# A two-block gated transformer layer on 8 cores: softmax denominators in four column strips, the low-rank mixing split around the turns, the means' product moved, gates on GpSimd, and the last sums reordered

## Chip, cores and metric

One Trainium2 chip, all 8 cores. Each core works on two of the sixteen batch rows and writes its own part of the output; the cores exchange nothing. The metric is the device time in microseconds (us) of the slowest core. Engines are called TensorE (PE in the profile, PEld for its weight loads), VectorE (DVE), ScalarE (ACT), GpSimd (POOL) and SyncE (SP, which here only issues DMAs).

## What is computed

`x` is (16, 64, 512) float32, `ctx` has the same shape. Four residual steps follow each other, each behind a layer norm over the last axis:

```python
x = x + tanh(g_xattn[0]) * cross_attention_over_time(layernorm(x), ctx)   # softmax over 512 keys, head size 64
x = x + tanh(g_ffn[0])   * (layernorm(x) @ kernel + bias + low-rank terms) # gate-mixed A, B and shared A, B, rank 32
x = x + tanh(g_xattn[1]) * channel_attention(layernorm(x), ctx, ctx)       # 8 heads of 64 columns, softmax over 64 channels
x = x + tanh(g_ffn[1])   * (layernorm(x) @ dequantised int8 weight.T + bias)
```

In the first step queries and keys both come from `ctx` and the values from `x`. The low-rank A and B of the second step are sums over 16 experts weighted by a row of `gate`. In the third step the heads are slices of the time axis and the attention runs over the 64 channels of a batch row. In the fourth the weights are int8 times one scale for each block of 64.

## The kernel before

A core holds its two batch rows as one tile of 128 partitions (2 x 64 channels) by 512 columns of time. Everything fits on the chip; each input is loaded once. The program is written out by hand, engine by engine, in one block for each engine; an engine executes its list in order, and every dependence between engines is a semaphore wait in that list. So the order around the change is the order of the code lines, and nothing else.

SyncE issues the loads in one queue (lines 265 to 278): packed weights a, x, packed weights b, bv0, four parts of the experts' A and B (`lora_ab`, 512 KB each), x transposed (`xt_in`), the kernel, and then what the later steps need.

**First step.** TensorE starts on dummy matmuls of constants (`keep_warm`, line 413; the second argument is the bank, the third the columns), then makes projected queries (line 433), natural scores (`natural`, line 438) from which VectorE takes row maxima (`maximum`, line 703), turns these into rows (`max_row`, line 444), the values (line 499), and transposed scores (`transposed`, line 451), which ScalarE takes the exponential of (`exponentials`, line 327). `weighted_values` (line 466) multiplies them with the values. VectorE sums the exponentials of the four key chunks (`sum_pair`, `sum_all`, lines 721 and 726, tiles pair_sum and prob_sum), and `denominators` (line 473) sums those over partitions on TensorE: four weight loads of 128x128 sums for one column of ones each, for each batch row. The product of the means with the value weights (line 507) stands between the transposed scores of the two batch rows; VectorE makes `bv0_g` of it (bv_g in the profile), and GpSimd adds that to xt (`xbt`, line 907). ScalarE copies the numerator out of its bank (`num`, line 343), TensorE turns it (line 523), VectorE inverts the denominators (`rec`, line 738) and forms x after the first step, transposed, in eight instructions (`x1t`, line 744).

**Second step.** TensorE mixes the experts (line 530): four parts of 128 expert rows, each for four column strips of 32, sixteen matmuls of 128x32 by 256 columns. ScalarE copies the B rows and VectorE the A rows (`a_rows`, line 748). TensorE turns x1t back (line 542) for VectorE's statistics (line 756) and for the residual, multiplies x1t with the kernel in two column halves (`under_kernel`, line 534), turns the A rows (line 549), which VectorE copies to `a_t` (line 758), and makes z and the correction for the mean. VectorE dequantises two of the four chunks of the last weight (w, line 752), GpSimd the two others, GpSimd also sums the kernel's rows (`kern_half`, `kern_sum`). Then VectorE adds the two column halves of the residual (x2, line 778).

**Third step.** The layer norm's factor is folded into the query weights: VectorE scales them by the inverse root (`wq1_s`, line 785, wq_s in the profile), ScalarE makes x2 less its mean, negated (line 377), and TensorE multiplies (line 596). The query bias is added to chunks 0 and 1 by a matmul of ones with the bias ahead of the products (line 587) and a copy on ScalarE (line 379), and to chunks 2 and 3 by VectorE (line 791). Behind that come scores (`scores`, line 601), softmax, `mix_heads` (line 624), which multiplies the probabilities with the output weights, and `head_outputs` (line 632). On GpSimd `weight_low` (line 915, tile w1_lo, w_lo in the profile) makes low parts of the last weight, one before and three after the third inverse root (`inverse_root`, line 869); TensorE sums their columns (line 621).

**Fourth step.** x3 is turned, split into a high and a low part, and multiplied with high and low weights (line 659) in two column halves. VectorE forms y3c (line 858, shift times column sums plus bias and residual) and x4 (line 862) of one half and then of the other; each half of x4 is stored as soon as it is there.

## Time and profile before

| | us |
|---|---|
| three runs | 54.87, 56.47, 58.02; median 56.47 |
| the profiled execution, slowest core | 54.53 |
| its span on that core (core 3), first to last instruction | 52.7 |
| spans of all cores | 49.6 to 52.7 |
| busy on core 3: TensorE | 45.9 |
| VectorE | 34.4 |
| ScalarE | 25.3 |
| GpSimd | 24.6 |

The profile records every instruction of each engine of the slowest core with start and duration, and the same for the other cores. A busy time is a sum of durations; it doesn't say whether anybody waited for the work. Matmuls overlap each other in the records, so TensorE's busy time is no measure of how full it is. "The chain" is the work that ended last, followed back from the last instruction through whatever released each step. A float32 matmul stands in the records as two passes, so sixteen matmuls are 32 records. Names of tiles have their numbers left out (x1t is the tile of that name, but w is w1, q is q1, bv_g is bv0_g). An edit inside a stretch that the chain doesn't pass through can leave the time as it is.

### The profile page before, as it was taken

How to read it: one execution, taken by the hardware profiler on the slowest of the kernel's cores; microseconds unless marked ns; L12 is line 12 of the kernel's file. 1: busy time of each engine (PE TensorE's matmuls, PEld its weight loads, DVE VectorE, ACT ScalarE, POOL GpSimd, SP SyncE). 2: the span in 40 equal slices, each digit the busy share in tenths (PEclk: the TensorE clock that was granted, in tenths of full speed). 3: DMA queues.
4: the chain of work that ended last, by engine and by line, in shares of the span. 5: the costliest groups of instructions: out<-in, count | busy, mean ns of one | idle time of the engine just before them, and what ended most of it. 6: DMA issues, size and time to landing. Idle time of an engine off the chain costs nothing.

```text
span 52.7 us, 926 instructions; the slowest of 8 cores (49.6 to 52.7 us)
## 1 busy us (share of the span) xinstructions
PE 45.9 (87%) x342; PEld 29.6 (56%) x342; DVE 34.4 (65%) x73; ACT 25.3 (48%) x55; POOL 24.6 (47%) x31
## 2 busy tenths in 40 slices
PE   4998999999989899999999999995999899996000
PEld 2335437639768328286567488821786696895000
DVE  2403982999619999608768999949575807997200
ACT  1907249955798930075193279660559351400000
POOL 5801804799207409995003996559960004820000
PEclk9999999999999999999999999999999999999975
DMA  0479988999999999996200000000000000000320
GB/s 0 98 265 266 274 192 149 214 323 308 224 357 317 261 289 338 306 357 277 93 31 0 0 0 0 6 0 0 0 0 12 6 0 0 0 0 0 122 82 8
DMA packets 2965, 6.82 MB, mean 129 GB/s; under 512 B 816, under 2 KB 1392, under 8 KB 2704
## 3 DMA queue, kind: packets, MB, share of 16 engines
q1 hardware_dynamic: 2672, 6.36, 41.4%
q10 hardware_dynamic: 288, 0.39, 2.4%
q8 instruction: 3, 0.05, 0.4%
q14 instruction: 2, 0.02, 0.1%
HBM read 6.49 MB, written 0.26 MB: 128 GB/s over the span
## 4 chain that ended last, share of the span: by engine, by line
PE 53%; DVE 20%; ACT 7%; DMA 7%; issue 3%; POOL 1%; DVEq 0%
PE banks L470 7%; DMA pack_a<-in_pack_a 7%; DVE w L752 6%; PE banks L441 5%; PE banks L659 5%; ACT prob L330 4%; PE banks L477 4%; PE banks L433 4%; PE banks L530 4%; PE banks L628 3%; PE banks L416 3%; PE banks L636 3%; DVE wq_s L785 2%; ACT prob L388 2%; PE banks L455 2%
## 5 line engine op out<-in xcount | busy, mean ns | idle before, releaser
L416 PE MATMUL banks<-const-bfloat16-1.0 128*128 128x512 bf16 (+1 forms) x16 | 6.2, 502 | 0.8 <-PEq L1003 0.8
L871 POOL TENSOR_TENSOR rstd<-var_eps,neg_half 128x1 f32<-128x1 f32 x4 | 2.2, 556 | 7.0 <-DVE var_eps L688 7.0
L705 DVE TENSOR_REDUCE neg_max<-banks 128x2 f32<-128x1024 f32 x4 | 4.6, 1217 | 1.2 <-PE banks L441 1.2
L918 POOL TENSOR_TENSOR w_lo<-w,w_hi 128x512 fp32r<-128x512 f32 x4 | 5.0, 1272 | 0.4 <-ACT w_hi L363 0.4
L535 PE MATMUL banks<-kern,x1t 128*128 128x256 f32 x16 | 4.5, 392 | 0.0
L330 ACT ACTIVATE prob<-banks 128x1024 f32<-128x1024 f32 (+1 forms) x5 | 4.1, 854 | 0.6 <-PE banks L456 0.6
L911 POOL TENSOR_TENSOR kern_half<-kern 128x512 f32<-128x512 f32 x2 | 3.3, 1650 | 2.1 <-DMA kern<-in_kern 2.1
L416 PEld LDWEIGHTS banks<-const-bfloat16-1.0 128*128 128x128 bf16 x16 | 1.9, 128 | 4.0 <-issue 4.0
L470 PE MATMUL banks<-prob,v 128*64 128x512 f32 x16 | 3.9, 605 | 0.2 <-ACT prob L330 0.2
L937 POOL TENSOR_TENSOR y<-x,bias_g 128x256 f32<-128x256 f32 x2 | 1.4, 728 | 5.1 <-DVE x L830 5.1
L724 DVE TENSOR_TENSOR pair_sum<-prob 128x512 f32<-128x512 f32 x4 | 3.6, 917 | 0.1
L455 PE MATMUL banks<-qa,ca 128*128 128x512 f32 x8 | 3.4, 430 | 0.1
L441 PE MATMUL banks<-ca,qa 128*128 128x512 f32 x8 | 3.2, 557 | 0.0
L456 PE MATMUL banks<-qb,cb 128*128 128x512 f32 x8 | 3.1, 392 | 0.0
L892 POOL TENSOR_TENSOR qb<-q_full,qa 64x512 fp32r<-64x512 f32 x2 | 2.6, 1280 | 1.1 <-ACT q_full L304 1.1
L752 DVE TENSOR_TENSOR w<-q_words,q_scale 128x512 f32<-128x512 int8 x2 | 3.0, 1560 | 0.0
L535 PEld LDWEIGHTS banks<-kern,x1t 128*128 128x128 f32 x16 | 2.7, 190 | 0.5 <-issue 0.2
L924 POOL TENSOR_TENSOR w<-q_f,q_scale 128x512 f32<-128x512 f32 x2 | 2.9, 1492 | 0.0
L477 PEld LDWEIGHTS banks<-ones,prob_sum 128*128 128x128 f32 x16 | 1.9, 191 | 1.6 <-issue 0.8
L907 POOL TENSOR_TENSOR xbt<-xt_in,bv_g 128x512 f32<-128x512 f32 x1 | 1.6, 1593 | 2.7 <-DVE bv_g L718 2.7
L343 ACT ACTIVATE num<-banks 128x512 f32<-128x512 f32 x1 | 0.6, 597 | 3.9 <-PE banks L470 3.9
L887 POOL TENSOR_TENSOR cb<-ctx,ca 64x512 fp32r<-64x512 f32 x1 | 1.3, 1257 | 2.6 <-ACT ca L293 2.6
(139 smaller groups left out, 107.4 us busy)
## 6 DMA issues: line engine op xcount, KB each, us to landing
lora_ab<-in_lora_ab SPq DMA_DIRECT2D x4, 512.0 KB, 9.1
kern<-in_kern SPq DMA_DIRECT2D x1, 1024.0 KB, 13.6
q_scale<-in_q_scale SPq DMA_DIRECT2D x1, 1024.0 KB, 16.5
bias_rows<-in_bias_rows SPq DMA_DIRECT2D x1, 512.0 KB, 13.4
pack_c<-in_pack_c SPq DMA_DIRECT2D x1, 321.0 KB, 13.8
ctx<-in_ctx ACTq DMA_DIRECT2D x1, 256.0 KB, 3.5
x_in<-in_x SPq DMA_DIRECT2D x1, 256.0 KB, 3.4
xt_in<-in_xt SPq DMA_DIRECT2D x1, 256.0 KB, 10.8
```

The costliest lines, as they stand in the source:

```text
L330: A(prob[:, b, 2 * g + j.start:2 * g + j.stop, :], pair(b, g)[:, j, :], ACT.Exp).then_inc(exp_done, 1)
L416: mm(bank[b][:, 0:width], idle_stationary, idle_moving[:, 0:width], start=True, stop=True)
L441: last = mm(pair(b, g)[:, j, :], qa[:, b, cols(2 * g + j)], ca[:, b, :], start=True, stop=True)
L455: mm(pair(b, g)[:, j, :], ca[:, b, cols(c)], qa[:, b, :], start=True, stop=False)
L470: last = mm(bank[0][rows(b), :], v0[:, c, b, :], prob[:, b, c, :], start=(c == 0), stop=(c == KC - 1))
L477: last = mm(bank[5][:, PB * k + b:PB * k + b + 1], prob_sum[:, b, cols(k)], ones[:, 0:1], start=True, stop=True)
L535: return mm(f0_part[h], x1t[:, k, :], kern[:, k, FFN_PART[h]], start=(k == 0), stop=False)
L705: v.tensor_reduce(neg_max[:, b, 2 * g:2 * g + 2], pair(b, g)[:], AX.X, ALU.max, negate=True).then_inc(max_done, 1)
L724: v.tensor_tensor(pair_sum[:, b, g, :], prob[:, b, 2 * g, :], prob[:, b, 2 * g + 1, :], ALU.add).then_inc(pair_sum_done, 1)
L752: v.tensor_tensor(w1[:, k, :], q8[:, k, :], q_scale[:, k, :], ALU.mult).then_inc(w1_dve_done, 1)
L911: g.tensor_tensor(kern_half[:, i, :], kern[:, 2 * i, :], kern[:, 2 * i + 1, :], ALU.add).then_inc(kern_added, 1)
L918: g.tensor_tensor(w1_lo[:, k, :], w1[:, k, :], w1_hi[:, k, :].bitcast(F32), ALU.subtract).then_inc(w1_lo_done, 1)
```

## The change

- `denominators` makes, for each batch row, two strips of 32 equal rows by 256 columns (ones of 32 columns as weights, the sums moving) in place of four one-column products. Both batch rows' denominators now stand behind all eight weighted values. ScalarE copies the four strips (`den`), and two small matmuls pick and turn one row of each strip, behind the turns of num; the reciprocal waits for these.
- The mixing of the experts is split: parts 0 and 1 ahead of the turns of num, parts 2 and 3 behind the denominators' turns. The turns of x1t are split too, two ahead of the first two matmuls under the kernel and two behind.
- The copy of the A rows moves from VectorE to ScalarE, ahead of the dequantising copies there; on VectorE a_t is copied ahead of the statistics.
- The product of the means is made where one of two dummies stood, ahead of the first row of maxima, into bank 1. ScalarE copies it negated (`u_neg`), and VectorE's bv0_g reads that copy. Two dummies of 256 columns are added at the program's start.
- xt is loaded ahead of the last two parts of the experts.
- GpSimd waits for the second prob_sum before `kern_half`, and for `wq1_s` before the three later `weight_low`.
- The query bias matmul is gone; VectorE adds the bias to both halves, and a second dummy stands in the matmul's place.
- `mix_heads` alternates the two batch rows for each head.
- The two y3c stand ahead of the two x4.

```diff
-            for i in range(LORA_PARTS):
+            for i in range(2):
                 sp.dma_start(lora_ab[:, i, :], a["lora_ab"][:, i, :]).then_inc(lora_in[i], 16)
             sp.dma_start(xt_in[:], a["xt"]).then_inc(xt_inn, 16)
+            for i in range(2, LORA_PARTS):
+                sp.dma_start(lora_ab[:, i, :], a["lora_ab"][:, i, :]).then_inc(lora_in[i], 16)
...
+            act.wait_ge(u_ready, 1)
+            A(u_neg[:], bank[1][:, 0:P], ACT.Copy, scale=-1.0).then_inc(u_done, 1)
             shift_row(0)
...
+            act.wait_ge(den_ready, 1)
+            A(den[:], bank[5][:, 0:T // 2], ACT.Copy).then_inc(den_done, 1)
+            act.wait_ge(mix_ready, 1)
+            A(a_rows[:], bank[3][0:LROWS, 0:T // 2], ACT.Copy).then_inc(a_rows_done, 1)
...
-            act.wait_ge(q1_ready, 1)
-            A(flat(q1[:, 0:2, :]), q1_half[0], ACT.Copy).then_inc(q1_low_done, 1)
...
-            keep_warm(2, 0, T // 2)
+            keep_warm(4, 0, T // 2)
...
-                for k in range(KC):
-                    last = mm(bank[5][:, PB * k + b:PB * k + b + 1], prob_sum[:, b, cols(k)], ones[:, 0:1], start=True, stop=True)
-                last.then_inc(den_ready, 1)
+                for h in range(2):
+                    strip = bank[5][R * (PB * b + h):R * (PB * b + h) + R, 0:T // 2]
+                    last = mm(strip, ones[:, 0:R], prob_sum[:, b, HALF[h]], start=True, stop=True)
+                return last
...
+            pe.wait_ge(den_done, 1)
+            strip_rows = ident.rearrange("p (s r) -> p s r", r=R)[:, :, 0]
+            for j in range(2):
+                last = mm(bank[5][:, 4 * j:4 * j + 4], den[:, cols(j)], strip_rows, start=True, stop=True)
+            last.then_inc(den_t_ready, 1)
+            mix_experts((2, 3)).then_inc(mix_ready, 1)
...
-            pe.wait_ge(bq1_done, 1)
-            mm(q1_half[0].rearrange("p (c d) -> p c d", c=2), ones[0:1, :],
-               bq1_s[0:1, :].unsqueeze(1).broadcast_to([1, 2, P]), start=True, stop=False)
             pe.wait_ge(x2_done, 2)
-            keep_warm(1, 7)
+            keep_warm(2, 7)
...
-                for b in range(PB):
-                    for h in range(H // 2):
+                for h in range(H // 2):
+                    for b in range(PB):
...
+            pool.wait_ge(prob_sum_done, 2)
             for i in range(2):
                 g.tensor_tensor(kern_half[:, i, :], kern[:, 2 * i, :], kern[:, 2 * i + 1, :], ALU.add).then_inc(kern_added, 1)
...
             inverse_root(2)
+            pool.wait_ge(wq1_done, 1)
             weight_low(1)
```

On TensorE, from the weighted values (out of prob and v) over the mixing (lora_ab) to z (a_t), the program before has:

```order
L470 MATMUL banks<-prob,v 64x512 x4
L477 MATMUL banks<-ones,prob_sum 128x1 x4
L470 MATMUL banks<-prob,v 64x512 x4
L477 MATMUL banks<-ones,prob_sum 128x1 x4
L523 MATMUL banks<-pack_b,num 128x128 x4
L530 MATMUL banks<-lora_ab,gate_select 32x256 x16
L542 MATMUL banks<-pack_b,x1t 128x128 x4
L535 MATMUL banks<-kern,x1t 128x256 x2
L549 MATMUL banks<-pack_b,a_rows 128x64 x2
```

and the changed one, at the same place:

```order
L477 MATMUL banks<-prob,v 64x512 x8
L485 MATMUL banks<-prob_sum,ones 32x256 x4
L533 MATMUL banks<-lora_ab,gate_select 32x256 x8
L542 MATMUL banks<-pack_b,num 128x128 x4
L547 MATMUL banks<-pack_b,den 128x4 x2
L533 MATMUL banks<-lora_ab,gate_select 32x256 x8
L561 MATMUL banks<-pack_b,x1t 128x128 x2
L552 MATMUL banks<-kern,x1t 128x256 x2
L561 MATMUL banks<-pack_b,x1t 128x128 x2
L571 MATMUL banks<-pack_b,a_rows 128x64 x2
```

The denominators shrink to four strips behind the values, half the mixing has moved ahead of the turns of num, and two matmuls on den are new.

On VectorE, between the reciprocal and the layer norm of the second step, the program before has:

```order
L738 RECIPROCAL rec<-banks 128x8
L744 SCALAR_TENSOR_TENSOR x1t<-banks,rec,xbt 128x64 x8
L748 COPY a_rows<-banks 64x256
L756 BN_STATS stats<-banks 128x6
L758 COPY a_t<-banks 128x2x2x32
L686 BN_AGGR mean_var<-stats 128x2
```

and the changed one:

```order
L757 RECIPROCAL rec<-banks 128x8
L763 SCALAR_TENSOR_TENSOR x1t<-banks,rec,xbt 128x64 x8
L767 COPY a_t<-banks 128x2x2x32
L776 BN_STATS stats<-banks 128x6
L705 BN_AGGR mean_var<-stats 128x2
```

The copy of the A rows has left the engine, and a_t and the statistics have changed places.

On VectorE's last rows, before (y3c and x are the two halves of the last sums):

```order
L853 TENSOR_SCALAR shift_g<-mean_var,rstd_g 128x1
L858 SCALAR_TENSOR_TENSOR y3c<-banks,shift_g,y 128x256
L862 SCALAR_TENSOR_TENSOR x<-banks,rstd_g,y3c 128x256
L858 SCALAR_TENSOR_TENSOR y3c<-banks,shift_g,y 128x256
L862 SCALAR_TENSOR_TENSOR x<-banks,rstd_g,y3c 128x256
```

The changed program has both y3c in a row and then both x.

## Rows read from the trace of the kernel before

**Rows 1.** Spans and mean granted TensorE clock of the cores, the slowest.

```profile
core 3: 52.7 us, clock 0.982
```

**Rows 2.** The chain, core 3, in order of time: start us, us, what.

```profile
17.96 1.94 PE banks L470 x8
...
22.75 0.98 PE banks L477 x8
...
24.22 1.86 PE banks L530 x32
...
26.68 0.87 PE banks L535 x4
...
29.55 2.95 DVE w L752 x2
...
35.43 1.29 DVE wq_s L785
...
36.76 1.16 PE banks L596 x8
...
41.20 1.70 PE banks L628 x29
...
43.54 0.70 PE banks L636 x16
```

**Rows 3.** Timeline, core 3, 19 to 29 us: start us, us, engine, line, what.

```profile
19.81 3.27 POOL L911 TENSOR_TENSOR kern_half<-kern 128x512 f32<-128x512 f32 x2 [2.06 <-DMA kern<-in_kern]
...
23.77 0.21 DVE L738 RECIPROCAL rec<-banks 128x8 f32<-128x8 f32 x1 [1.84 <-PE banks L477]
24.14 1.63 DVE L744 SCALAR_TENSOR_TENSOR x1t<-banks,rec,xbt 128x64 f32<-128x64 f32 x8 [0.17 <-PE banks L523]
...
26.71 0.70 DVE L756 BATCH_NORM_STATS2 stats<-banks 128x6 f32<-128x512 f32 x1
...
27.85 0.29 DVE L758 COPY a_t<-banks 128x128 f32<-128x128 f32 x1 [0.43 <-PE banks L549]
```

**Rows 4.** The page's costliest groups: ScalarE's copy of the numerator.

```profile
L343 ACT ACTIVATE num<-banks 128x512 f32<-128x512 f32 x1 | 0.6, 597 | 3.9 <-PE banks L470 3.9
```

**Rows 5.** Tile prob_sum, its writer: ns min/median/max, first and last start.

```profile
L728 DVE TENSOR_TENSOR prob_sum<-pair_sum x2: 691/1180/1668, 18.3 to 20.3; 128x512 f32<-128x512 f32 x2
```

**Rows 6.** Timeline, core 3, 28 to 39 us.

```profile
28.61 0.22 DVE L765 TENSOR_SCALAR bq_s<-pack_c 128x128 f32<-128x128 f32 x1
...
34.62 0.91 ACT L377 ACTIVATE x_neg<-x,mean_var 128x256 f32<-128x256 f32 x2 [0.74 <-DVE mean_var L686]
...
35.36 3.72 POOL L918 TENSOR_TENSOR w_lo<-w,w_hi 128x512 fp32r<-128x512 f32 x3
```

**Rows 7.** Timeline, core 3, from 46.9 us: the last sums.

```profile
46.95 0.48 DVE L858 SCALAR_TENSOR_TENSOR y3c<-banks,shift_g,y 128x256 f32<-128x256 f32 x1
...
47.74 0.48 DVE L862 SCALAR_TENSOR_TENSOR x<-banks,rstd_g,y3c 128x256 f32<-128x256 f32 x1 [0.30 <-PE banks L659]
...
48.65 0.48 DVE L862 SCALAR_TENSOR_TENSOR x<-banks,rstd_g,y3c 128x256 f32<-128x256 f32 x1
```

**Rows 8.** Timeline of TensorE, first 12 us: core 0, then core 3 from its first product.

```profile
0.78 3.57 PE L416 MATMUL banks<-const-bfloat16-1.0 128*128 128x512 bf16 x9 [0.78 <-PEq L1003]
4.14 0.53 PE L424 MATMUL banks<-pack_a 128*128 128x65 f32 x2
...
5.17 1.73 PE L433 MATMUL banks<-ctx,m_sb 64*65 64x256 f32 x8
...
10.20 0.60 PE L448 MATMUL banks<-pack_b,neg_max 128*1 128x128 f32 x4
...
4.61 0.66 PE L424 MATMUL banks<-pack_a 128*128 128x65 f32 x2 [0.26 <-DMA pack_a<-in_pack_a]
...
5.77 1.97 PE L433 MATMUL banks<-ctx,m_sb 64*65 64x256 f32 x8
...
11.46 0.60 PE L448 MATMUL banks<-pack_b,neg_max 128*1 128x128 f32 x4
```

More of the change, by code:

```diff
@@ L513, in _, with mix_experts @@
             weighted_values(1, 3)
+            weighted_values(2, 4)
+            weighted_values(3, 5).then_inc(num_ready, 1)
             pe.wait_ge(ones_done, 1)
             denominators(0)
-            weighted_values(2, 4)
-            weighted_values(3, 5).then_inc(num_ready, 1)
-            denominators(1)
+            denominators(1).then_inc(den_ready, 1)
+            def mix_experts(ks):
+                for k in ks:
+                    pe.wait_ge(lora_in[k], 16)
+                    for t in range(4):
+                        last = mm(bank[3][R * t:R * t + R, 0:T // 2], gate_select[:, k, :], lora_ab[:, k, cols(t, T // 2)],
+                                  start=(k == 0), stop=(k == LORA_PARTS - 1))
+                return last
+            pe.wait_ge(select_done, 1)
+            mix_experts((0, 1))
             pe.wait_ge(num_done, 1)
@@ L538, in under_lora, with turn_x1 @@
                 mm(f0_part[h], zt[:, 0:P], b_stack[:, FFN_PART[h]], start=False, stop=True).then_inc(f0_ready, 1)
-            for k in range(KC):
-                pe.wait_ge(x1t_done, PB * k + PB)
-                last = turn(bank[4][:, cols(k)], x1t[:, k, :], ident)
-            last.then_inc(x1_ready, 1)
+            def turn_x1(ks):
+                for k in ks:
+                    pe.wait_ge(x1t_done, PB * k + PB)
+                    last = turn(bank[4][:, cols(k)], x1t[:, k, :], ident)
+                return last
+            turn_x1((0, 1))
             pe.wait_ge(kern_in, 16)
@@ L546, in _ @@
             under_kernel(0, 1)
+            turn_x1((2, 3)).then_inc(x1_ready, 1)
             pe.wait_ge(a_rows_done, 1)
```

55 lines of the change are left out of this document (25 added, 30 removed).

## The prediction

> **What bounds the kernel now.** I read the cores first, then the chain of waits, then the timeline where the chain changes hands. The profiled execution took 54.53 us: a span of 52.7 us on core 3 [rows 1] and 1.8 us around it. The three runs have a median of 56.47 us (54.87 to 58.02), so this execution lies below all of them. I work in its microseconds and carry the share over to the median at the end. A measurement of this kernel tells about 2% from no change, which is 1.1 us here.
>
> The chain [rows 2] is to be read by engine. From 17.96 to about 27.8 it is TensorE without a gap: weighted values, denominators, turns, mixing, the first matmuls under the kernel. Then VectorE holds it: two dequantising products (2.95 us) stand ahead of the second residual, so whatever TensorE wins before 29.5 is worth only what VectorE's own queue wins. After that comes one short instruction with a long time: the scaling of the query weights, 1.29 us, and TensorE's projection starts right behind it at 36.76. Then small matmuls for the heads, then the last feed-forward. So three kinds of edit have to be told apart: those in TensorE's stretch ahead of VectorE's queue, those on the scaling, those at the end.
>
> **The collision with GpSimd (gate on the low weight parts).** wq_s, 128x128 from SBUF, takes 1.28 us; bq_s, the same shape of the same operation, takes 0.22 us with GpSimd nearly free [rows 6]. Under wq_s GpSimd runs three subtractions of 1.24 us each, the first from 35.36 to about 36.60, and wq_s ends right behind it, at 36.72. The change lets GpSimd begin them only when wq_s is done. I take 0.22 us for it: 1.28 - 0.22 = 1.06 less. What is late next: the negated x2 on ScalarE is there at 34.62 + 0.91 = 35.53, wq_s would be at 35.43 + 0.22 = 35.65, so it stays last and the projection starts at about 35.7 in place of 36.76. Term: -1.05. The ends: 0 (wq_s is slow by itself) and -1.06. The price to GpSimd: its three subtractions begin 0.3 us later and end at about 39.4, while their readers on TensorE (column sums ahead of the head mixing, which begins at 41.20 and would begin at 40.15) have 0.7 us to spare. Queued behind the gate stand only these three, y3 and the last inverse root, all needed after 43.
> The Trainium skill, SBUF, "Who interferes with whom", says that the pair of ports which VectorE and GpSimd share is an exclusive lock and that the loser is blocked for the other's whole instruction. By that rule the term is all of the 1.06; by a reading in which two engines merely share bandwidth the three subtractions would be stretched too, and the term would be about half. Their even 1.24 us and the end of wq_s right behind the first of them agree with the rule.
>
> **Denominators, turns, mixing (17.96 to 28.05).** Before: values from 17.96, denominators of one batch row (0.98), values, denominators of the other from 22.75 (0.98), turns, and the reciprocal at 23.77 [rows 2, 3]. After: the values end the first 0.98 sooner, at 22.75 - 0.98 = 21.77. Four strips of 32 columns by 256 are of the mixing's kind, sixteen of which take 1.86, so 0.12 each: 22.2. ScalarE's copies lie beside it: num's takes 0.60 for 512 columns [rows 4], so num is there at 22.4 and den (256 columns, about 0.4) at 22.8. Half the mixing (0.93) until 23.2, the four turns of num (0.5, their place in the chain between 22.75 + 0.98 and 24.22) until 23.7, two small matmuls on den with full weights at the price of the old denominators (0.98 for 4, so 0.5) until 24.2. The reciprocal starts at about 24.25, not 23.77, and the eight x1t (1.63) end at 26.15 in place of 25.77. So the eight old denominators are cheaper by 1.5 us on TensorE and yet x1t is 0.4 us later, since half the mixing and the new turns now stand ahead of the reciprocal.
> TensorE then: second half of the mixing until 25.15, two turns until 25.5, two matmuls under the kernel (0.87) until 26.4, the two other turns until 26.7, which is when VectorE's statistics begin now too (26.71) [rows 3]. The rows of A are copied by ScalarE long before; their turns end at 27.05. On VectorE a_t now goes first: 27.1 to 27.4, statistics (0.70) until 28.1, and the aggregate there, where it also stands now, behind a_t's 27.85 + 0.29. TensorE has won 0.7 us here, but VectorE's queue, which holds the chain until 36.7, starts where it did. Term: +0.05. Ends: +0.4 (x1t's delay passes through whole) and -0.4 (x1_ready comes earlier by the a_rows copy that VectorE no longer makes).
> The Trainium skill, TensorEngine Tiling (Array Packing), "Key Properties", says that a change of tiling mode drains TensorE. The change adds one pair of such switches (32 columns, 128, 32, 128). The chain's rows of the mixing and its neighbours join without a hole, so the rows price it at nothing to a few hundredths; by the rule alone the term would be worse by a drain twice, which still lies on TensorE's side, with 0.7 us of cover.
>
> **xt, query bias of layer 0, kern sums.** VectorE's bv_g waits for the means' product, which now stands behind half of the transposed scores; with it ahead of the first row of maxima bv_g waits for nothing, and xt is issued ahead of 1 MB of lora. So GpSimd's xbt ends sooner and the sums of the exponentials are no longer held. Now the second prob_sum takes 1.67 us while kern_half runs on GpSimd, the first 0.69 [rows 3, 5]; the gate on kern_half removes that. But the second sum is needed only when the values end (21.77), and ends at 20.3 + 1.67 = 22.0 even now. So the gate on kern_half pays for what the new order would otherwise lose (0.2), and little more. kern_sum ends by 25, used at 29.7. The product itself takes a dummy's place; ScalarE's copy of it lies between two waits. Term: 0, ends -0.3 and +0.1. Query bias of layer 1: low and high half both on VectorE, which is idle there; TensorE's dummy behind the projection ends after the low half, so scores start where they did. Term: 0, ends -0.05 and +0.1.
>
> **Head mixing.** Now four heads of one batch row follow each other in one 64x64 corner of the array: 32 passes take 1.70 us. The outputs, which alternate the corners as the mixing now will, take 0.70 for 16 [rows 2]. So 0.15 less per half; but the second half waits for its own normalised probabilities, so one of the two is lost. Term: -0.1, ends 0 and -0.3.
>
> **End.** y3c of the second half moves ahead of x4 of the first. Now: y3c 46.95 to 47.43, x4 at 47.74, y3c, x4 at 48.65 to 49.13 [rows 7]. After: both y3c until 47.9, x4 at 47.93 and at 48.42 to 48.9. The first store starts 0.2 later, the last 0.2 sooner, and the last ends the program. Term: -0.2, ends 0 and -0.25.
>
> **The dummies at the start.** Two more of 256 columns. The first nine (seven of 512 columns, two of 256) run at the low level (1.2 GHz), 0.42 us for 512 columns: from 0.78 to 4.14 on core 0 [rows 8]; the mean granted clock of core 3 is 0.982 all the same [rows 1]. Two halves are 0.42 more. So the queue is blocked until 4.56 in place of 4.14. Core 0, whose first product starts at 4.14, loses 0.42; core 3, which waits for its load until 4.61, loses nothing [rows 8]. On the other side: core 0, whose TensorE had no hole before its product, reaches the maxima 5.03 us after the projections' start (10.20 - 5.17) and core 3, with a hole ahead of it, after 5.69 (11.46 - 5.77): core 3 is at the high level (2.4 GHz) later. The dummies fill that hole. If core 3 then does as core 0, -0.65. Ends -0.65 and +0.42. Only some executions have such a late core as their slowest; I take half: -0.3.
>
> **Sum.** -1.05 + 0.05 + 0 + 0 - 0.1 - 0.2 - 0.3 = -1.6 us: 52.9 for the profiled execution, which is 2.9%; on the median 56.47 x 0.971 = 54.8.
>
> **Rivals.**
> 1. The first stage gains too and core 3's hole is the cause of its late clock: -0.3 and -0.35 more, -2.25, 4.1%: 54.1. For it: the slowest core is one with a hole, and 1.3 us behind core 0 at the maxima [rows 8]. Against: the last stores' landing also decides which core is slowest. 0.20.
> 2. The detour decides: x1t 0.4 later and a_t ahead of the statistics, waiting for its turns on TensorE, passes whole into VectorE's queue. -1.6 + 0.75 = -0.85: 55.6, within 2%. For it: 1.5 us of TensorE's gain is spent on exactly what VectorE waits for. Against: statistics start at x1_ready, which the sum puts at the same 26.7. 0.15.
> 3. The gate does not do what it is for: wq_s is slow by its two operations and the per-partition factor. Then -1.6 + 1.05 = -0.55: 55.9, within 2%. Against: the end of wq_s right behind GpSimd's. 0.08.
> 4. Slower: the clock. With the real products pushed back by the dummies, the high level comes not ahead of the first maxima but behind them, on the slowest core. Each us of full-rate work costs one more at half rate. Between the first maxima (11.46) and the first values (17.96) lie 6.5 us; I estimate 2.5 of them so lost: -1.3 (the sum without the dummies' term) + 2.5 = +1.2, 57.7. It decides from 1.3 us on. Against: dummies only add to what keeps the level up. 0.07.
>
> **How the numbers follow.** Forecast 0.50, its own range 54.2 to 55.4 (the terms' ends taken singly). Faster by over 2%: 0.42 of the forecast (0.08 of it falls short of 1.1 us) and all of rival 1: 0.62. Within 2%: 0.08 + 0.15 + 0.08 and 0.02 of rival 4: 0.33. Slower: 0.05. The range: below, rival 1 on a run as fast as the fastest one shown (54.87 - 2.2 = 52.7); above, rival 3 and the spread of the runs, 56.5.
>
> **What would show it.** wq_s at 0.2 to 0.3 us and the projection right behind it; from the first value matmul to the second residual (14.6 us now) unchanged within 0.2; prob_sum at 0.7; the reciprocal later, not sooner, against the first value matmul; both y3c side by side; from the projection's start to the last store's issue 0.3 shorter. Wrong would be: wq_s still above 1 us, a second residual that comes 0.5 us sooner or later against the values, or a core that is at the low level beyond 10 us.

## The result, and the profile after

| | before | after |
|---|---|---|
| median beside each other, us | 55.67 (54.58 to 58.02, 4 runs) | 50.73 (50.22 to 50.81, 4 runs) |
| ratio | | 0.925, 95% interval 0.914 to 0.936 |
| again on another chip (e5), us | 53.67 (52.76 to 57.19, 11 runs) | 50.59 (50.40 to 50.80, 6 runs) |
| ratio | | 0.955, 0.949 to 0.961 |
| profiled execution, us | 54.53 | 50.70 |

The prediction said 54.8 with a range of 52.7 to 56.5, a gain of 2.9%. The gain is 7.5% on the first chip and 4.5% on the second: more than predicted on both, and the time lies below the range. Ratios leave out executions that are 1.5% above the fastest of their kernel; a single core that is late by 1 to 2 us can be enough for that, so I also read every execution's spans.

Spans and granted clock of the cores of the changed kernel:

```profile
core 2: 48.7 us, clock 1.000
core 3: 48.1 us, clock 0.999
...
core 7: 47.9 us, clock 0.999
die 0 (median of its cores): 48.5 us, clock 1.000
```

Before, core 3 was the slowest at 52.7 [rows 1] and the median core had about 50.1. So 4.0 us of span went between the two profiled executions, and only 1.6 of them from the median core. The other 2.4 are the distance between the slowest core and the median core: 2.6 before, 0.2 after. Everything below treats these two parts apart. "Median core" is the median of the eight spans of an execution, "the gap" is the slowest span minus it.

The chain of the changed kernel, core 2, in order of time (start us, us, what):

```profile
0.78 4.00 PE banks L423 x11
...
28.00 2.95 POOL w L944 x2
...
34.30 0.30 DVE wq_s L802
34.65 1.16 PE banks L615 x8
...
40.00 0.68 PE banks L647 x16
...
42.81 3.17 PE banks L678 x24
46.07 0.48 DVE x L881
```

The chain now runs over GpSimd's dequantising products, which VectorE's lie beside. wq_s is 0.30 and the projection starts right behind it; a half of the head mixing is 0.68 for 16 passes, where the row of before has 1.70 for 29 [rows 2].

The timeline of the same core where the order was changed:

```profile
17.65 3.17 PE L477 MATMUL banks<-prob,v 128*64 128x512 f32 x14
...
19.70 2.54 POOL L931 TENSOR_TENSOR kern_half<-kern 128x512 f32<-128x512 f32 x2 [4.53 <-DVE prob_sum L747]
20.76 0.64 PE L485 MATMUL banks<-prob_sum,ones 128*32 128x256 f32 x8
...
21.21 1.05 PE L533 MATMUL banks<-lora_ab,gate_select 128*32 128x256 f32 x16
...
22.68 0.51 PE L547 MATMUL banks<-pack_b,den 128*128 128x4 f32 x4
...
23.23 0.21 DVE L757 RECIPROCAL rec<-banks 128x8 f32<-128x8 f32 x1 [3.67 <-PE banks L547]
23.47 1.63 DVE L763 SCALAR_TENSOR_TENSOR x1t<-banks,rec,xbt 128x64 f32<-128x64 f32 x8
...
26.10 0.29 DVE L767 COPY a_t<-banks 128x128 f32<-128x128 f32 x1 [1.00 <-PE banks L571]
26.31 0.69 DVE L776 BATCH_NORM_STATS2 stats<-banks 128x6 f32<-128x512 f32 x1
...
28.45 3.05 DVE L772 TENSOR_TENSOR w<-q_words,q_scale 128x512 f32<-128x512 int8 x2
...
31.43 0.47 DVE L795 SCALAR_TENSOR_TENSOR x<-banks,rstd_g,y 128x256 f32<-128x256 f32 x1
...
34.67 2.50 POOL L938 TENSOR_TENSOR w_lo<-w,w_hi 128x512 fp32r<-128x512 f32 x2 [0.40 <-DVE wq_s L802]
```

The first value matmul of this core starts at 17.17. kern_half waits for the sums, and the writer of prob_sum has lost its long second time:

```profile
L747 DVE TENSOR_TENSOR prob_sum<-pair_sum x2: 691/691/691, 16.6 to 18.9; 128x512 f32<-128x512 f32 x2
```

The two kernels by stage, each from one start to the next. The stages agree between the cores of a profile within 0.03, but for the first and the last and for single cores that are told of below:

| stage | before | after | difference |
|---|---|---|---|
| first row of maxima to first value matmul | 6.50 | 6.50 | 0 |
| to the reciprocal | 5.81 | 6.05 | +0.24 |
| to VectorE's statistics of x1 | 2.95 | 3.09 | +0.14 |
| to the second residual | 5.83 | 5.12 | -0.71 |
| to wq_s | 2.88 | 2.87 | 0 |
| to the projection | 1.33 | 0.34 | -0.99 |
| to the head mixing | 4.44 | 4.44 | 0 |
| to the last feed-forward | 3.87 | 3.60 | -0.27 |
| to the last x4 | 3.59 | 3.39 | -0.20 |

They add up to -1.79, and the median core went from 50.0 to 48.2 (e5).

### The profile page after: what moved, and what is told of

The parts are those of the page before. It is cut to its first block, busy times and chain, and to the rows that moved or that the text cites. A ratio compares the mean times of both kernels' runs of the same rounds, so it can differ in the third digit from the quotient of the medians.

```text
span 48.6 us, 923 instructions; the slowest of 8 cores (47.9 to 48.7 us)
## 1 busy us (share of the span) xinstructions
PE 43.0 (88%) x338; PEld 27.2 (56%) x338; DVE 32.0 (66%) x73; ACT 26.1 (54%) x57; POOL 24.1 (50%) x31
## 4 chain that ended last, share of the span: by engine, by line
PE 56%; ACT 12%; POOL 12%; DVE 9%; issue 5%; ACTq 0%; POOLq 0%; DVEq 0%
PE banks L423 10%; PE banks L477 8%; PE banks L678 7%; POOL w L944 6%; ACT prob L335 4%; PE banks L533 4%; POOL w_lo L938 3%; ACT prob L395 3%; PE banks L462 3%; PE banks L448 2%; PE banks L655 2%; PE banks L615 2%; POOL rstd L890 2%; PE banks L463 2%; PE banks L440 2%
## 5 line engine op out<-in xcount | busy, mean ns | idle before, releaser
L938 POOL TENSOR_TENSOR w_lo<-w,w_hi 128x512 fp32r<-128x512 f32 x4 | 5.5, 1386 | 0.4 <-DVE wq_s L802 0.4
L931 POOL TENSOR_TENSOR kern_half<-kern 128x512 f32<-128x512 f32 x2 | 2.6, 1303 | 4.5 <-DVE prob_sum L747 4.5
L448 PE MATMUL banks<-ca,qa 128*128 128x512 f32 x8 | 2.4, 424 | 0.4 <-ACT q_full L309 0.4
L372 ACT ACTIVATE w_hi<-w 128x512 fp32r<-128x512 f32 x4 | 2.3, 622 | 0.5 <-POOL w L944 0.5
L477 PEld LDWEIGHTS banks<-prob,v 128*64 128x64 f32 x16 | 1.1, 136 | 2.3 <-issue 1.4
L395 ACT ACTIVATE prob<-banks,head_max 128x64 f32<-128x64 f32 x4 | 1.2, 312 | 1.9 <-DVE head_max L824 1.9
```

The costliest lines, as they stand in the source:

```text
L448: last = mm(pair(b, g)[:, j, :], qa[:, b, cols(2 * g + j)], ca[:, b, :], start=True, stop=True)
L477: last = mm(bank[0][rows(b), :], v0[:, c, b, :], prob[:, b, c, :], start=(c == 0), stop=(c == KC - 1))
L938: g.tensor_tensor(w1_lo[:, k, :], w1[:, k, :], w1_hi[:, k, :].bitcast(F32), ALU.subtract).then_inc(w1_lo_done, 1)
```

## The experiments

"Before" in an edit means that the kernel before was edited, "after" the changed one. The same quantities for all are in the table: the matmul records of TensorE (two for a float32 matmul, as in the profile), the medians over the executions, and, from the profile, on how many of 8 cores an instruction transfer (below) falls ahead of the landing of the last store, and on how many the last store lands late. The runs were made on five chips. The kernel before ran beside each of them, with medians of 53.5 to 54.2 us and a gap of 1.5 to 2.0, so a difference of a few tenths between rows says nothing by itself; the stages of a profile are the same on every chip.

| kernel | matmuls | us | median core | gap, median (range) | transfers | late |
|---|---|---|---|---|---|---|
| before (the one profiled; runs with e5) | 342 | 53.67 | 49.95 | 2.0 (0.4 to 4.4) | 6 | 2 |
| after (runs of e5) | 338 | 50.59 | 48.20 | 0.4 (0.3 to 0.7) | 0 | 0 |
| e1 before, dummies | 344 | 53.07 | 50.05 | 1.1 (0.8 to 1.5) | 3 | 1 |
| e2 before, gate | 342 | 52.30 | 49.12 | 1.6 (0.5 to 4.9) | 1 | 0 |
| e9 before, sums | 341 | 53.27 | 50.00 | 1.5 (0.2 to 2.8) | 5 | 2 |
| e10 before, sums and dummies | 343 | 53.26 | 50.02 | 1.5 (0.8 to 2.5) | 2 | 2 |
| e16 before, query bias | 341 | 53.27 | 49.92 | 1.5 (1.2 to 3.0) | 4 | 2 |
| e14 after, old denominators | 342 | 51.98 | 48.73 | 1.6 (1.1 to 1.9) | 2 | 2 |
| e15 after, old query bias | 339 | 51.72 | 48.47 | 1.5 (1.2 to 1.6) | 1 | 1 |
| e17 after, 4 matmuls more | 342 | 51.48 | 48.27 | 1.3 (0.4 to 2.4) | 1 | 0 |
| e13 before, denominators | 338 | 54.57 | 50.27 | 1.9 (0.8 to 4.5) | 0 | 0 |
| e18 before, 4 matmuls less | 338 | 53.43 | 49.82 | 1.6 (0.4 to 2.8) | 0 | 0 |
| e3 after, old dummies | 336 | 51.28 | 48.20 | 1.4 (0.5 to 2.9) | 0 | 0 |
| e4 after, no gate | 338 | 51.63 | 49.10 | 0.9 (0.4 to 1.2) | 0 | 0 |
| e6 after, old y3c | 338 | 50.74 | 48.35 | 0.5 (0.2 to 0.7) | 0 | 0 |
| e7 after, xt late | 338 | 50.89 | 48.12 | 0.6 (0.3 to 1.1) | 0 | 0 |
| e8 after, old heads | 338 | 50.82 | 48.48 | 0.5 (0.2 to 0.8) | 0 | 0 |
| e11 after, no kern gate | 338 | 50.57 | 48.23 | 0.5 (0.4 to 3.1) | 0 | 0 |
| e12 after, dequantise late | 338 | 50.54 | 48.02 | 0.4 (0.1 to 0.5) | 0 | 0 |

### Single edits: what each does to the median core

**e1, the dummies alone.**

```diff
-            keep_warm(2, 0, T // 2)
+            keep_warm(4, 0, T // 2)
```

> The kernel before with one edit: four dummies of 256 columns at the start in place of two. Theory A (the slowest core of the kernel before is one whose TensorE reaches its high level late, and the two dummies prevent that): faster than before by 0.7 to 1.3 us, no core with its first row of maxima later than 10.9 us. Theory B (the whole gain is made of local savings behind 17 us): within 0.3 us of before, or slower by up to 0.4, since the first product is queued 0.42 later.

Ratio 0.989 (0.984 to 0.993), median core unchanged, gap 1.1 instead of 1.7 beside it. That is a gain of 0.5 to 0.6 us, more than theory B allows and less than theory A asks for. No core of its profile needs more than 5.04 us from the projections' start to the maxima, where core 3 needed 5.69 [rows 8].

**e2, the gate alone.**

```diff
+            pool.wait_ge(wq1_done, 1)
             weight_low(1)
```

> The kernel before with one edit: GpSimd waits for the scaled query weights before the three later subtractions. If the two engines collide: wq_s takes 0.2 to 0.3 us in place of 1.28 and the kernel is 0.9 to 1.1 us faster. If wq_s is slow by itself: it stays at 1.28 and the time stays.

wq_s took 0.28, the median core's span fell by 1.0 (50.10 to 49.12), ratio 0.968 (0.962 to 0.973).

**e3 and e4, the changed kernel without the dummies and without the gate:** the edits of e1 and e2, backwards.

> The changed kernel with two dummies of 256 columns at the start in place of four. Theory A: slower than the changed kernel by 0.7 to 1.3 us in most executions (a core with its first row of maxima at 11.3 us or later). Theory B: the same within 0.3 us, or up to 0.4 faster.

> The changed kernel without GpSimd's wait for the scaled query weights. If they collide: wq_s takes about 1.28 us again and the kernel is 0.9 to 1.1 us slower than the changed one (about 51.7). Otherwise no difference.

e3: 51.28 us; the median core is at 48.20 as in e5, the gap is 1.4. Its profile has no late first row of maxima, though, and its ratio to before (0.957) is that of e5 (0.955), so that these runs don't show what made its gap larger. What the dummies do, they do to the spread and not to the local sum. e4: wq_s is back at 1.28 and the median core at 49.10, so the gate is worth 0.9 to 1.0 in either direction.

**e5, the changed kernel again,** with no edit.

> The changed kernel as it is, beside three versions of it on the same chip. Both theories: 0.925 to 0.95 of before. Median core 1.8 us below the median core of before, the rest of the gain in the distance from the median core to the slowest one (0.3 to 0.6 us here, 1.5 to 1.7 before).

50.59 us, ratio 0.955 (0.949 to 0.961), just above the 0.925 to 0.95 that was expected. The median core is 1.75 below that of before and the gap never exceeds 0.7 us.

**e6, y3c and x4 in the old order; e7, xt behind all of lora; e8, one batch row's heads after the other's.**

```diff
-            for h in range(2):
                 dve.wait_ge(y3c_done, h + 1)
```

```diff
-                for h in range(H // 2):
-                    for b in range(PB):
+                for b in range(PB):
+                    for h in range(H // 2):
```

```diff
-            for i in range(2):
+            for i in range(LORA_PARTS):
                 sp.dma_start(lora_ab[:, i, :], a["lora_ab"][:, i, :]).then_inc(lora_in[i], 16)
             sp.dma_start(xt_in[:], a["xt"]).then_inc(xt_inn, 16)
```

> The changed kernel with the last sums in the old order (y3c, x4, y3c, x4). Local theory: every core 0.2 us slower and nothing else, stores land 2.1 to 2.3 us behind the last issue. Store theory (the old order is what makes single cores' last stores land 1.4 us late): besides, at least one core in most executions ends 3.5 us behind its last issue, and the slowest core is 1.2 us or more above the median core.

> The changed kernel with x transposed loaded behind all four parts of the experts again. Load theory (late xt holds the sums of the exponentials on single cores): the median core unchanged, single cores 0.3 to 1.5 us later between the first value matmul and the reciprocal, the slowest core up by 0.3 us or more. Rival: xt has slack by now, since bv_g is early; no difference over 0.2 us.

> The changed kernel with the head mixing in the old order (all four heads of a batch row, then of the other). If alternation alone gave the 0.27 us between the first head product and the last feed-forward: all of it comes back, the time 0.25 to 0.3 us above the changed kernel's. If it gave the 0.1 us of the forecast: 0.1, and the rest is ScalarE's earlier free time.

e6: the last stage is 3.59 again (+0.20), nothing else moves, so the y3c order isn't what keeps the stores in time. e7: all stages unchanged; the load order is worth nothing that these runs show. e8: head mixing to feed-forward is 3.87 again, the whole +0.27.

**e9 and e10, the moved sums in the kernel before, without and with the dummies.** The means' product in a dummy's place, the negated copy, xt ahead of two parts of lora, kern_half behind both sums; e10 has the edit of e1 as well.

```diff
-            keep_warm(2, 1)
+            keep_warm(1, 1)
+            pe.wait_ge(wv0_done, 1)
+            mm(bank[1][:, 0:P], mean_var[0][:, 0:1].broadcast_to([P, P]), wv0_g[:], start=True, stop=True).then_inc(u_ready, 1)
...
+            pool.wait_ge(prob_sum_done, 2)
```

> The kernel before with three of the edits around the sums: the means' product in the place of one dummy of the second row of dummies (into its own bank, with a negated copy on ScalarE), the last two low-rank weight parts on SyncE behind the transfer of xt, and kern_half behind both sums. Denominators, mixing, the gate on wq_s, the last stage and the first row of dummies stay as before. Theory (the gap between the slowest and the median core is the late clock of the first stage, this edit only moves what single cores lose around the first sums): median core's span unchanged at 50.0 within 0.2; first value matmul to reciprocal 5.81 on the median core and on all others too; first value matmul to the second residual 14.6, so that the 0.33 us which the whole change takes there belong to denominators, mixing and what follows them; cores with the late clock are still there and the gap stays at 0.8 to 1.5; 53.2 to 53.6 us beside a before of 53.6. Rival (single cores that are held around the sums make most of the gap): gap 0.3 to 0.7, 52.3 to 52.6 us.

> The one before with four instead of two half-width dummies ahead of the keys as well. Theory (late clock and held sums together make the gap of the kernel before): gap 0.3 to 0.7 as in the changed kernel, median core's span 50.0, so 52.2 to 52.5 us, a ratio near 0.978. Rival (the gap comes from what is left here, denominators of six strips or the wait ahead of the residual's weights): gap of 1 us or more, 53.0 us or more.

e9: 1.006 (0.998 to 1.013), e10: 1.011 (1.000 to 1.022): no gain. So the dummies that gave 1.1% in e1 gave none in e10. From the first value matmul to the second residual it is 14.6 in both, on every core. My theory that late clock and held sums make the whole gap fell with e10: no core of its profile had either, and the gap was 1.5. Two cores had spans of 51.1 and 51.8, and on both the last store was issued when the others issued theirs.

**e11, no wait ahead of kern_half; e12, VectorE's second dequantise behind the statistics.** e12 moves ScalarE's high part of the same chunk as well, behind the copy of the values.

```diff
-            pool.wait_ge(prob_sum_done, 2)
```

```diff
             dequantise(0)
-            dequantise(3)
...
             aggregate(2)
+            dequantise(3)
```

> The changed kernel without kern_half's wait for both sums on GpSimd. Theory (the wait costs nothing and gives nothing on the median core): 50.6 us within 0.2, all stages as in the changed kernel, first value matmul to reciprocal 6.05 on the median core. Rival (kern_half beside the sums on VectorE holds them): single cores with 0.3 us or more longer from the first value matmul to the reciprocal, and a gap of 1 us or more; or the sums later on all cores by 0.2 to 0.6 us.

> The changed kernel with VectorE's dequantise of the last weight behind the residual's second aggregate instead of ahead of it, and ScalarE's high half of the same weight behind the first value rows. In the changed kernel this dequantise (3.05 us for the residual's weights) stands on VectorE between the first residual and the second. Theory (it is the term that holds the second residual): first value matmul to second residual shorter by 0.6 to 1.0 us, the gate to the query weights no later than that, and 49.7 to 50.1 us. Rival (the second residual is held by the mixing matmuls and the a_t rows instead, or the queries wait for the dequantised weight): second residual earlier but the projections no earlier, 50.5 to 50.9 us.

e11: 50.57, all stages as in the changed kernel, so its wait isn't needed there. e12: the second residual comes 0.63 sooner and wq_s 0.40 later against it, so the median core wins 0.2; the time is 50.54, which can't be told from e5's. The 0.6 to 1.0 us sooner was met (0.63), the 49.7 to 50.1 us wasn't. Its timeline, core 4:

```profile
28.19 1.37 DVE L773 TENSOR_TENSOR w<-q_words,q_scale 128x512 f32<-128x512 int8 x1
30.53 0.48 DVE L795 SCALAR_TENSOR_TENSOR x<-banks,rstd_g,y 128x256 f32<-128x256 f32 x1 [0.97 <-PE banks L556]
...
32.67 0.68 DVE L773 TENSOR_TENSOR w<-q_words,q_scale 128x512 f32<-128x512 int8 x1
33.79 0.28 DVE L803 TENSOR_SCALAR wq_s<-pack_c,rstd 128x128 f32<-128x128 f32 x1 [0.44 <-POOL rstd L891]
```

VectorE now waits for TensorE ahead of the residual: the term behind the dequantise was TensorE, 0.6 us away. The same dequantise takes 1.37 where GpSimd dequantises too and 0.68 where it is nearly free.

### The gap: an instruction transfer in the way of the last stores

e10 sent me to the DMA queues. This is core 2 of e14, which is late, and core 6 of the same profile, which is not; 45 to 50.5 us in 40 slices, then the queues with packets, MB and share of 16 engines, then the issue of each store to its landing:

```profile
GB/s 0 0 0 0 0 0 0 0 0 134 335 328 97 0 60 298 462 187 8 0 0 0 0 0 7 7 15 7 15 22 22 22 0 0 0 0 0 0 0 0
...
q10 hardware_dynamic: 144, 0.13, 7.0%
q8 instruction: 1, 0.02, 1.2%
...
out_x<-x SPq DMA_DIRECT2D x1, 128.0 KB, 2.3
out_x<-x ACTq DMA_DIRECT2D x1, 128.0 KB, 3.7
```

```profile
GB/s 0 0 0 0 0 0 0 60 320 343 224 8 7 261 357 291 37 0 0 0 0 0 0 0 0 0 0 0 0 0 0 0 0 0 0 0 0 0 0 0
...
out_x<-x SPq DMA_DIRECT2D x1, 128.0 KB, 1.7
out_x<-x ACTq DMA_DIRECT2D x1, 128.0 KB, 1.8
```

Core 2 has one packet more, on the queue of instructions: 1.2% of 16 engines over 5.5 us, so about 1.1 us on a single DMA engine. Most packets of the two stores run at full rate beside it, and then a trickle of 7 to 22 GB/s follows. Added up it is 16 KB, a sixteenth of the two stores' 256 KB: what is left is the share of one engine. The last store lands 3.7 us after its issue, not 1.8. Over the 160 cores of 20 profiles (before, after, e1 to e18) the rule has no exception: on 12 cores this packet falls between 0.1 and 1.4 us behind the issue of the last store, and on exactly these the span ends 3.3 to 4.3 us behind that issue; on the other 148 it ends 2.1 to 2.5 behind it. On the rest the packet comes 1.4 to 2.1 us ahead of the issue, over 3 us behind it, or not in the trace at all.

Core 3 of the kernel before, the one profiled, is one of the twelve:

```profile
49.16 0.35 ACTq L403 DMA_DIRECT2D out_x<-x  x1
...
PEclk9999999999999999999999999999999999999975
...
q8 instruction: 1, 0.02, 1.0%
...
out_x<-x ACTq DMA_DIRECT2D x1, 128.0 KB, 3.2
```

Core 0 issues its last store at 47.92 and ends at 50.1. So of the 2.6 us that core 3 is longer, 1.2 lie ahead of the issue, and it has them at the first row of maxima already (11.46 and 10.20 [rows 8]); the other 1.4 lie behind it, 3.5 in place of 2.2. The mean clock of 0.982 [rows 1] comes from the end too: the two low digits are the last slices, in which TensorE has nothing left to do and the core waits for the landing.

**e13 to e16: which edit takes the transfer away.** e13 is the kernel before with only the denominators, the mixing, a_rows and the x1 turns of the change; e14 the changed kernel with the old ones; e15 the changed kernel with the old query bias; e16 the kernel before with the new query bias. The core of e13's edit (e14's is the same backwards), then of e16's (e15's backwards):

```diff
-                for k in range(KC):
-                    last = mm(bank[5][:, PB * k + b:PB * k + b + 1], prob_sum[:, b, cols(k)], ones[:, 0:1], start=True, stop=True)
+                for h in range(2):
+                    strip = bank[5][R * (PB * b + h):R * (PB * b + h) + R, 0:T // 2]
+                    last = mm(strip, ones[:, 0:R], prob_sum[:, b, HALF[h]], start=True, stop=True)
```

```diff
-            mm(q1_half[0].rearrange("p (c d) -> p c d", c=2), ones[0:1, :],
-               bq1_s[0:1, :].unsqueeze(1).broadcast_to([1, 2, P]), start=True, stop=False)
```

> The kernel before with the new denominators (four strips, turned by two matmuls), the mixing split around the turns, a_rows on ScalarE and the order of the x1 turns, and nothing else of the change. Theory (these edits carry the 0.33 us from the first value matmul to the second residual, and the late instruction transfer of the query's edit stays): first value matmul to reciprocal 6.05, to second residual 14.26, median core 49.7; transfers of the instruction queue in the last 4 us on some of the cores, gap of slowest to median core 0.8 or more, 52.8 to 53.3 us. Rival (these edits also take the late instruction transfer away): none of the eight cores has it, gap 0.2 to 0.7, 52.0 to 52.3 us. Second rival (the 0.33 us need the moved sums): value to second residual 14.6.

> The changed kernel with the old denominators, the old mixing behind the turns, a_rows on VectorE and the old order of the x1 turns; every other edit stays. Theory (they carry the 0.33 us): first value matmul to reciprocal 5.81, to second residual 14.6, median core 48.5. If they do not cause the gap: no instruction transfer ahead of the last stores on any core and gap 0.2 to 0.7, 50.9 to 51.1 us. Rival (they cause it): the transfer is back on some cores, gap 0.8 or more, 51.4 us or more.

> The changed kernel with the query's bias as before: for the first half by a matmul of ones and the bias row with a copy on ScalarE, for the second half on VectorE. Theory (the query bias costs and gives nothing on the median core, but its matmul and its copy lengthen the programs of TensorE and ScalarE): stages unchanged within 0.1, median core 48.2; the late instruction transfer is back on some cores and the gap is 0.8 or more, 51.2 us or more. Rival: no transfer, gap 0.2 to 0.7, 50.6 us.

> The kernel before with the query's bias on VectorE for both halves and nothing else. Theory (that edit removes the late instruction transfer): median core 50.0, no core with the transfer ahead of its last store, gap 0.2 to 0.7, 52.2 to 52.5 us, a ratio near 0.978. Rival: transfer on some cores, gap 0.8 or more, 53.0 us or more, a ratio of 0.99 or more.

By stage e13 and e14 agree: from the first value matmul to the second residual the new denominators and mixing take 14.26 where nothing holds them (e13, cores 1, 6, 7: 6.05 + 3.08 + 5.11), the old ones 14.58 (e14). By the transfer, no edit alone explains it: it is back in e14 and, on one core, in e15, and it is gone in e13 but not in e16. What sorts the kernels is the length of TensorE's program, the table's second column: 25 transfers on the 72 cores of the nine kernels with 339 to 344 matmuls, none on the 88 cores of the eleven with 336 to 338. In the changed kernel one matmul more (e15) or four (e14) come with a gap of 1.5 and 1.6 in place of 0.4. In the kernel before four fewer (e13) come with no smaller gap (1.9): its median is 54.57, where 53.3 at most was expected.

**e17 and e18, the length alone.** e17 is the changed kernel with its four dummies of 256 columns cut into eight of 128, e18 the kernel before with four of its later dummies left out.

```diff
-            keep_warm(4, 0, T // 2)
+            keep_warm(8, 0, T // 4)
```

```diff
-            keep_warm(2, 1)
+            keep_warm(1, 1)
...
-            keep_warm(1, 7)
...
-            keep_warm(1, 7)
...
-            keep_warm(1, 2, T // 2)
```

> The changed kernel with the four dummies of 256 columns of the first row cut into eight of 128 columns: the same columns, four matmuls more, 342 instead of 338. Theory (the length of TensorE's program decides whether an instruction transfer falls ahead of the end of the last stores): median core 48.2 as before, all stages unchanged, the transfer back on two or more of eight cores, last stores 1.1 to 2 us late where it meets them, gap of slowest to median core 0.8 or more, 51.2 to 51.9 us. Rival (the edits themselves remove it, not the count): no such transfer, gap 0.2 to 0.7, 50.6 us.

> The kernel before without four of its later dummies (one of the second row, both around the queries, the half one of the last stage), so 338 matmuls on TensorE. Theory: no instruction transfer ahead of the last stores, last store issue to span end 2.1 to 2.3 on all cores, median core 50.0 to 50.3 (the holes of the dummies may cost up to 0.3), gap 0.3 to 1.0 (cores with a late clock stay), 52.0 to 52.8 us. Rival: transfer on some cores, last stores late on them, gap 1.0 or more, 53.3 us or more.

e17: same columns, same stages, median core 48.27. The transfer is in the trace of four cores, of one 1.9 us ahead of the last issue, of three 3.1 to 3.2 behind it (e5 has two, at 3.4 and 3.9). None met a store in this profile. The ratio is 0.953 (0.946 to 0.960), as in e5. Four of its six executions are at 51.31 or more, each with a core 1.2 to 2.4 us above the median core; e5 never has that, but e3 has it in three of six (1.1 to 1.8) with 336 matmuls and no transfer in its profile. So the expectation is half met: the count brings the transfer forward, on one core where two were expected, and that this brings the gap back isn't shown. e18: no transfer ahead of the stores, where the kernel before has six, and on every core the span ends 2.1 to 2.2 behind the last issue. Its time did not fall, though, as it should have (52.0 to 52.8 expected, 53.43 measured): the gap stayed at 1.6, and other cores are late for other reasons. Three of its executions have a core at full clock 1.9 to 2.8 us above the median core, and no profile shows why.

**The second cause: the clock on a single core.** e18's core 4 takes 5.63 from the projection to the head mixing, the other seven 4.37. Two-us windows from 36 us of core 4 and core 3 (busy us of TensorE, its weight loads, VectorE, ScalarE, GpSimd, then the granted clock):

```profile
36.00:38.00 2.00, 1.88 (x40) 1.56 (x38) 1.06 (x3) 0.99 (x3) 1.98 (x2) 0.85 0.04 8
38.00:40.00 2.00, 2.00 (x9) 1.60 (x6) 1.51 (x5) 2.00 (x10) 0.00 (x0) 0.50 0.00 0
40.00:42.00 2.00, 2.00 (x20) 1.44 (x20) 0.87 (x3) 0.18 (x1) 0.00 (x0) 0.79 0.02 4
```

```profile
36.00:38.00 2.00, 1.88 (x40) 1.58 (x40) 1.12 (x4) 1.06 (x3) 1.91 (x2) 1.00 0.03 8
38.00:40.00 2.00, 1.81 (x8) 1.15 (x7) 1.43 (x5) 2.00 (x10) 0.00 (x0) 1.00 0.02 4
40.00:42.00 2.00, 1.99 (x45) 1.88 (x46) 0.80 (x3) 0.58 (x3) 0.00 (x0) 1.00 0.00 0
```

0.50 is 1.2 GHz. On both cores TensorE had stood idle for 1.01 us ahead of the projection, waiting for wq_s at its old 1.28; one of them fell. In e13, with 1.25 us and more of idle time there, four cores of eight did (5.51 to 5.81). The kernel before has 0.65 us there and the changed kernel 0.68; none of their cores fell in the profiles, nor did any core of e4, which has 1.66, or of e16, which has 1.05. So this cause is seen where an edit lengthens the hole without the gate, and no profile shows it as a part of the gap of the kernel before.

**The third cause: held sums.** In e13 five cores have 6.65 to 6.80 from the first value matmul to the reciprocal, not 6.05, and GpSimd's kern_half lies beside the sums. On core 0 the second sum takes 1.78 us, where the changed kernel's takes 0.69:

```profile
18.75 1.78 DVE L748 TENSOR_TENSOR prob_sum<-pair_sum 128x512 f32<-128x512 f32 x1
...
19.95 1.75 POOL L929 TENSOR_TENSOR kern_half<-kern 128x512 f32<-128x512 f32 x1
...
20.59 0.14 PEld L483 LDWEIGHTS banks<-prob_sum,ones 128*32 128x32 f32 x4 [0.56 <-DVE prob_sum L748]
...
23.05 0.21 DVE L758 RECIPROCAL rec<-banks 128x8 f32<-128x8 f32 x1 [2.51 <-PE banks L545]
```

The changed kernel never shows this, nor do e7 and e11, which each take one part of the moved sums back. Among the kernels with the old sums, single cores of before, e1 and e2 have it too (6.20 to 7.29 instead of 5.81). Which part is enough wasn't tried further.

**The fourth: a late first row of maxima.** Four cores need 5.69 to 5.70 us from the projections' start to the maxima, cores 3 and 7 of before and cores 5 and 6 of e2. All four are among the 56 cores of the seven kernels with two dummies of 256 columns at the start; the 104 cores of the thirteen with more need 5.1 at most.

## Why the prediction was wrong

**The step that failed: the spread of the cores was priced as "the dummies at the start", -0.3.** The prediction took the slowest core's own terms and subtracted them. But 1.3 of the 3.1 us of e5's medians (2.4 of 4.0 in the profiled executions) is the gap. It named the late clock of core 3 and, under rival 1, that "the last stores' landing also decides which core is slowest", and then put that landing at nothing in the sum. On the profiled core 3 it was 1.4 us. The page of before had the transfer in its DMA part, a queue of kind "instruction", which I did not read. The profiles show what single cores of the kernel before and its variants lose and the changed kernel's don't: 1.1 to 2.1 us by the transfer, 0.4 to 1.5 by held sums, 0.65 by late maxima. How much of the 1.3 belongs to each isn't shown. To take away one alone was not enough in the kernel before: the transfer in e18, the maxima and the sums together in e10. Rival 1 (54.1) had the right direction. Of its two mechanisms, the stretch from the maxima to the first values gained nothing (6.50 both times); the late maxima of single cores did go, but the dummies alone (e1) were worth 1.1%, and with them e10 gained nothing.

**Gate on the low weight parts, -1.05: right.** 0.99 by the stage, 0.9 to 1.0 by e2 and e4. wq_s took 0.28 to 0.30 where 0.22 was said. Rival 3 is refuted. What was not seen is that without the gate the rest of the change makes TensorE idle for longer ahead of the projection (1.66 us in e4, 0.68 with the gate), and that the clock can fall there, as in e13 and e18. e2's own gap (1.6) doesn't show a gain from it.

**Denominators, turns, mixing, +0.05: wrong in sign, -0.33.** The reciprocal comes later, as said, but by 0.24 and not 0.5; a_t starts 8.93 us behind the first value matmul (26.10 - 17.17) where 9.14 was worked out (27.1 - 17.96), and the statistics 9.14 behind it, where 9.44 was worked out. The step "VectorE's queue starts where it did" failed: the two dequantising products start 11.28 behind the first values (28.45 - 17.17), 11.59 before (29.55 - 17.96) [rows 2]. My durations for TensorE's stretch were too long by some 0.3; the lower end, -0.4, had it. Rival 2 is refuted.

**Head mixing, -0.1: too small, -0.27 (e8).** 32 passes in turn take 1.36 (0.68 twice) where 29 took 1.70. I let one of the two halves be lost to the wait for the second half's probabilities; neither is.

**End, -0.2: right**, 0.20 by the stage and by e6. **xt, sums, query bias, 0: right for the median core** (e7, e9, e11, e15, e16 move no stage there); on single cores they are not nothing, as e13's held sums and e15's matmul count show. **Rival 4** (the clock) is refuted: no core of the changed kernel's profile is below 0.999.

So the local terms add up to -1.79 where they were put at -1.3 without the dummies, which is a third of the miss on the second chip; the other two thirds are the gap. Why the first chip's runs of before are 2 us above the others' was not tried.

## What to carry to other kernels

On eight cores the time is a maximum, so price two things: the median core and what makes a single core late. Look at the spans of all cores, find what the late ones have in common (here the end of the last store, the granted clock by stage, a sum beside GpSimd), and put a probability on each of them going away. Don't count on the gain of one cause while others are left: e18 lost its transfers and gained nothing. Where a store ends the program, read the DMA part of that stretch for every queue, instructions too, and try a few instructions more or fewer on the longest program.

## What the runs showed of the hardware

- Near the end of the program an instruction transfer of 0.02 MB holds one of the 16 DMA engines for 0.9 to 1.7 us, and a store of 128 KB spread over all of them lands 1.1 to 2.1 us later if it meets it (12 cores). The Trainium skill, "Runtime: NRT & Kernel Launch", section "Instruction fetch mechanics", says that each engine's program is fetched in 16 KiB blocks of 256 instructions, through a DMA queue that the engine's sequencer drives, and that the cost of crossing from one block to the next is mostly hidden. Size and the dependence on the program's length agree with that, and on 148 of 160 cores it was hidden; on the twelve it met the last store. Which engine's program q8 serves isn't shown by these runs: its transfer at 36 to 39 us keeps its place in the program when two dummies are added ahead of it (e1, e3).
- Why some cores of one execution have the last transfer and others with the same program have not, stays open.
- TensorE's clock fell to 0.50 on one core of eight behind an idle time of 1.01 us (e18) and on four of eight behind 1.25 us and more (e13), and on none behind 1.05 us (e16) or 1.66 us (e4): the same hole costs 1.1 to 1.4 us on one core and nothing on its neighbour.
- VectorE's operations beside GpSimd's are longer also outside wq_s: 1.37 us beside them and 0.68 us nearly free of them for the same dequantise of another chunk (e12).
